# Scan stage: the skip term D u as diagonal matrix products, y copied from PSUM by ScalarE

**Trace summary.** One profiled execution on the slowest core, in us unless ns is written; L12 is line 12 of the kernel. 1 busy time (PEld: TensorE's weight loads), 2 busy tenths in 40 slices (PEclk: granted clock), 3 DMA queues, 4 the chain that ended last, 5 costly groups with the idle time before them and its releaser, 6 DMA issues. The chain is left out here.

```text
span 9310.7 us, 126662 instructions
## 1 busy us (share of the span) xinstructions
PE 7949.4 (85%) x35705; PEld 4952.9 (53%) x35705; DVE 6761.0 (73%) x8479; ACT 4380.2 (47%) x9386; POOL 5323.8 (57%) x2575
## 2 busy tenths in 40 slices
PE   7999999998777775888888888888888888789888
PEld 4666666665666552444444444444444444466666
DVE  3555555555588885999999999999999999833333
ACT  1222222222677763666665666656666666411111
POOL 0000000000688885888788878888787887655554
PEclk9999999999899986999999999999999999889999
DMA  5666565664333332433433333333333334255554
GB/s 137 149 152 151 145 160 143 146 159 112 86 94 99 96 96 73 90 85 83 94 84 85 92 84 84 92 84 92 86 84 84 93 82 95 74 129 136 132 136 127
DMA packets 698168, 1001.88 MB, mean 108 GB/s; under 512 B 436589, under 2 KB 565189, under 8 KB 674885
## 3 DMA queue, kind: packets, MB, share of 16 engines
q1 hardware_dynamic: 660294, 823.48, 36.4%
q10 hardware_dynamic: 31519, 131.36, 5.3%
q0 software_dynamic: 5632, 38.62, 1.8%
HBM read 819.89 MB, written 209.22 MB: 111 GB/s over the span
## 5 line engine op out<-in xcount | busy, mean ns | idle before, releaser
L1689 POOL TENSOR_TENSOR l_hc<-l_h,l_crep 128x1176 f32<-128x1176 f32 x1024 | 2531.7, 2477 | 846.6 <-DVE l_h L1728 437.4
L1497 PE MATMUL l_psum_y<-l_hc,l_ident 128*128 128x392 f32 x6168 | 2298.0, 518 | 87.4 <-DVE l_y L1739 82.0
L446 PE MATMUL l_psum_conv<-l_hi,l_toep 112*128 112x432 f16 (+8 forms) x7680 | 1999.7, 329 | 4.8 <-issue 3.6
L1497 PEld LDWEIGHTS l_psum_y<-l_hc,l_ident 128*128 128x128 f32 x6168 | 1225.3, 201 | 997.0 <-issue 153.9
L1728 DVE TENSOR_TENSOR_SCAN l_h<-l_decay,l_psum_dub 128x1179 f32<-128x1179 f32 x576 | 1502.7, 2609 | 53.5
L1593 ACT ACTIVATE l_decay<-l_delta,l_aneg 128x392 f32<-128x392 f32 x2313 | 1310.4, 611 | 1.2 <-POOL l_delta L1645 0.5
L446 PE MATMUL l_psum_conv<-l_lo,l_toep 112*128 112x432 f16 (+8 forms) x3840 | 1261.2, 328 | 0.0
L402 POOL DMA_DIRECT2D l_x<-in_x x32 | 16.6, 518 | 1983.2 <-DVEq L661 1929.1
L1712 DVE TENSOR_TENSOR l_psum_dub<-l_du,l_psum_b 128x1179 f32<-128x1179 f32 x768 | 1067.0, 1389 | 86.2 <-ACT l_du L1580 48.1
L951 POOL TENSOR_TENSOR l_acc<-l_acc,l_prod 96x1568 f32<-96x1568 f32 x256 | 900.6, 3520 | 198.1 <-ACT l_prod L1067 184.2
L446 PEld LDWEIGHTS l_psum_conv<-l_hi,l_toep 112*128 112x128 f16 x7680 | 761.2, 99 | 470.5 <-issue 9.9
(11 more groups left out here) (247 smaller groups left out, 13657.9 us busy)
## 6 DMA issues: line engine op xcount, KB each, us to landing
l_toep<-taps_l SPq DMA_DIRECT2D x384, 645.8 KB
l_crep<-bc_seq SPq DMA_DIRECT2D x1028, 196.0 KB, 3.6
l_toep<-copies SPq DMA_DIRECT2D x384, 154.0 KB
l_brep<-bc_seq SPq DMA_DIRECT2D x514, 98.0 KB, 3.2
l_x<-x ACTq DMA_DIRECT2D x33, 1344.0 KB, 14.6
out_dram<-l_out ACTq DMA_DIRECT2D x32, 1260.0 KB, 7.7
l_x<-x SPq DMA_DIRECT2D x132, 294.0 KB, 7.0
x<-l_xo SPq DMA_DIRECT2D x390, 98.0 KB, 2.4
```

Of the source, the lines that this page charges most:

```text
L446: last = mm(CV[j][:, i0 * B:(i0 + n) * B], rows_[:, r * PITCH:r * PITCH + OUT], img[:, p, i0 + d:i0 + d + n, c * B:(c + 1) * B], start=(d ...
L1497: last = mm(Yb[k][:, 0:TS], ident[:], hc[:, n % RING, k, :], start=(n == 0), stop=(n == NST - 1))
L1689: nc.gpsimd.tensor_tensor(hc[:, n % RING], h[:, n % 4, :, 1:TE], crep[:, q % CRING, n % CN, :].unsqueeze(1).to_broadcast([128, ND, TS]), A ...
```

**Old kernel.**

| | us |
|---|---|
| time, median of 3 | 9304.38 (9300.33 to 9315.34) |
| the profiled execution | 9312.37 |
| its span | 9310.7 |
| TensorE busy over the span | 7949.4 (85%) |
| VectorE busy | 6761.0 (73%) |
| GpSimd busy | 5323.8 (57%) |
| ScalarE busy | 4380.2 (47%) |

**Task.**

```python
def _selective_scan(x_in, delta, A, Bm, Cm, D):
    ...
    def step(h, inp):
        d_t, x_t, b_t, c_t = inp
        h = jnp.exp(d_t[..., None] * A) * h + (d_t * x_t)[..., None] * b_t[:, None, :]
        y_t = jnp.einsum('bdn,bn->bd', h, c_t)
        return (h, y_t)
    ...
    return y + x_in * D
proj = seq @ W_proj.T + b_proj
x_in = proj[..., :DIM]
...
y = _selective_scan(x_in, delta, A, Bm, Cm, D)
out = y @ W_out.T + b_out
```

**Patch.** A weight tile of three 128x128 diagonals with D on them is made once. TensorE multiplies u by it and adds it to the sum of the same step, after the sum of the fifth state (in the ninth turn of the loop over states). The finished sum is then copied from PSUM to y by ScalarE, in the fifth turn of the next step, where VectorE used to compute D u + sum. TensorE's first sum of a step waits for the copy of each chunk by itself, no longer for all three.

```diff
--- before.py
+++ after.py
@@ -1239,6 +1239,7 @@
         decay = sb("decay", [128, 4, ND, TE])
         h = sb("h", [128, 4, ND, TE])
         zero = sb("zero", [128, ND])
+        dmat = sb("d_diagonal", [128, ND, 128])
         gaps = sb("gaps", [128, H * (TAPS3.pitch - W)])
         state = sb("state", [128, NST, ND])
         hc = sb("hc", [128, RING, ND, TS])
@@ -1404,7 +1405,7 @@
 
             sp.sem_inc(stored, 96)
             sp.sem_inc(stat_stored, 32)
-            sp.wait_ge(ready, 13)
+            sp.wait_ge(ready, 16)
             load_gn(0)
             load(0, 0, 0)
             load(0, 1, 0)
@@ -1489,17 +1490,23 @@
                 pe.wait_ge(dub_done, at(i, j, NV, nth(n) + 1))
                 mm(Bb[:, 0:TE], sel[:, n, :], bcs[:, j % 2, :], start=True, stop=True).then_inc(b_done, 1)
 
+            def add_skip(i, j):
+
+                pe.wait_ge(p_kept, at(i, j, PREP, PREP))
+                for k in range(ND):
+                    mm(Yb[k][:, 0:TS], dmat[:, k, :], u[:, j % 2, k, :], start=False, stop=False)
+
             def add_state(i, j, n):
                 pe.wait_ge(hc_done, at(i, j, NST, n + RING + 1))
-                if n == 0:
-                    pe.wait_ge(ys_done, at(i, j + 1, ND))
                 for k in range(ND):
+                    if n == 0:
+                        pe.wait_ge(ys_done, at(i, j, ND, k + 1))
                     last = mm(Yb[k][:, 0:TS], ident[:], hc[:, n % RING, k, :], start=(n == 0), stop=(n == NST - 1))
                 last.then_inc(y_done, 1)
 
             pe.wait_ge(consts, 16 * 9)
             pe.sem_inc(y_done, RING - BACKLOG)
-            pe.wait_ge(ready, 13)
+            pe.wait_ge(ready, 16)
             for k in range(ND):
                 mm(Yb[k][:, 0:TS], ident[:], hc[:, 0, k, :], start=True, stop=False)
             for n in range(PREP):
@@ -1519,6 +1526,8 @@
                         if n == BACKLOG:
                             spread(i, j, n + 1)
                         add_state(i, *divmod(j * NST + n - BACKLOG, NST))
+                        if n == 8:
+                            add_skip(i, j)
                         if not pooled(n) and n != BACKLOG:
                             spread(i, *divmod(j * NST + n + 1 + pooled(n + 1), NST))
             for n in range(NST - BACKLOG, NST):
@@ -1556,6 +1565,13 @@
                     k = n - UGROUP
                     a_(u[:, j % 2, k, :], Pb[:, 0:TS], ACT.Identity, bias=vec[:, k, 0:1]).then_inc(p_kept, 1)
 
+            def finish_y(i, j):
+
+                act.wait_ge(y_done, at(i, j + 1, NST, RING))
+                act.wait_ge(out_done, at(i, j + 2, ND))
+                for k in range(ND):
+                    a_(ys[:, k, :], Yb[k][:, 0:TS], ACT.Copy).then_inc(ys_done, 1)
+
             def softplus(i, j):
 
                 act.wait_ge(p_kept, at(i, j, PREP, ND))
@@ -1599,7 +1615,7 @@
 
             act.wait_ge(consts, 16 * 9)
             a_(aneg[:], alog[:], ACT.Exp).then_inc(soft, 1)
-            act.wait_ge(ready, 13)
+            act.wait_ge(ready, 16)
             normalise(0, 0)
             for n in range(PREP):
                 keep(0, 0, n)
@@ -1615,6 +1631,8 @@
                     for n in range(NST):
                         if n > 0 or j > 0:
                             keep_state(i, *divmod(j * NST + n - 1, NST))
+                        if n == BACKLOG:
+                            finish_y(i, j - 1)
                         if not pooled(n + 3):
                             decays(i, *divmod(j * NST + n + 3, NST), 0)
                             decays(i, *divmod(j * NST + n + 3, NST), 1)
@@ -1635,6 +1653,7 @@
                         if pooled(n + 1):
                             for k in range(0 if fused(n) else 1, ND):
                                 decay_psum(i, j, n + 1, k)
+            finish_y(PAIRS, -1)
 
         @block.gpsimd
         def _(pool):
@@ -1732,12 +1751,6 @@
                             start = 0.0 if j == 0 else state[:, n, k:k + 1]
                             v.tensor_tensor_scan(h[:, n % 4, k, 1:TE], decay[:, nth(n) % 4, k, 1:TE], Db[:, k, 1:TE], start, ALU.mult, ALU.add).then_inc(h_done, 1)
 
-            def finish_y(i, j):
-
-                dve.wait_ge(y_done, at(i, j + 1, NST, RING))
-                for k in range(ND):
-                    v.scalar_tensor_tensor(ys[:, k, :], u[:, j % 2, k, :], vec[:, k, 3:4], Yb[k][:, 0:TS], ALU.mult, ALU.add).then_inc(ys_done, 1)
-
             def residual(i, j, k):
                 dve.wait_ge(p_done, q_out(i, j, k) + 1)
                 if k == 0:
@@ -1760,6 +1773,8 @@
 
             dve.wait_ge(soft, 1)
             v.tensor_scalar(aneg[:], aneg[:], -1.0, None, ALU.mult).then_inc(ready, 1)
+            for k in range(ND):
+                v.tensor_scalar(dmat[:, k, :], ident[:], vec[:, k, 3:4], None, ALU.mult).then_inc(ready, 1)
             v.tensor_tensor(b_dt[:], vec[:, :, 1], vec[:, :, 2], ALU.add).then_inc(ready, 1)
             v.memset(u[:, 1], 0.0).then_inc(ready, 1)
             v.memset(xc[:, 3], 0.0).then_inc(ready, 1)
@@ -1770,9 +1785,9 @@
             v.memset(gaps[:], 0.0).then_inc(ready, 1)
             v.memset(decay[:, :, :, 0], 0.0).then_inc(ready, 1)
             v.memset(bcs[:, :, 0], 0.0).then_inc(ready, 1)
-            dve.wait_ge(ready, 12)
+            dve.wait_ge(ready, 15)
             v.memset(bcs[0:2 * BROWS // 2, :, 0], 1.0).then_inc(ready, 1)
-            dve.wait_ge(ready, 13)
+            dve.wait_ge(ready, 16)
             dve.sem_inc(dub_done, 1)
             dve.sem_inc(h_done, 4 * ND)
             dve.sem_inc(out_done, 2 * ND)
@@ -1785,13 +1800,11 @@
                             statistics(i, j - 2)
                             if j == 1:
                                 image_statistics(i)
-                        if n == BACKLOG:
-                            finish_y(i, j - 1)
                         scan(i, j, n)
                         if n in ISSUE[PREP:]:
                             residual(i, j - 1, ISSUE.index(n) - PREP)
             statistics(PAIRS, -2)
-            finish_y(PAIRS, -1)
+            dve.wait_ge(stat_done, PAIRS * (STEPS + 1) + 1)
             for k in range(ND):
                 residual(PAIRS, -1, k)
             statistics(PAIRS, -1)
```

**Estimate beforehand.** The prediction took VectorE to bound the scan stage: 107 us off, some 10 us given back to small waits and DRAM loads, about 1 us of set-up, so 9304 - 96 = 9208 us, range 9170 to 9258.

**After the run.** The edit saved 0.95% of the run time.

The changed kernel takes 9209.56 us (median of 4 runs, 9200.82 to 9213.55); the kernel before took 9302.35 us in the same comparison. The ratio is 0.9905, with a 95% interval of 0.9891 to 0.9918.

A forecast was written before the change was run, and what follows sets the result against it.

The forecast's parts named there:

- some 10 us given back to small waits: Whole kernel: some 10 us of the 107 us lost again to small waits and to DRAM loads that get no faster.
- VectorE's work is the bound, and 107 us of it come off the time: Scan stage: VectorE is the bounding engine; three operations, a 1.68 us block, leave each of 64 steps, 107 us.
- TensorE comes forward as much as VectorE, so the wait at the eighth state stays as long: Each scan step: TensorE's 1.34 us wait for y goes, it gains about 1.6 us; VectorE's 1.39 us wait stays about as long.
- ScalarE has room, and the copies come early enough: Each scan step: three ScalarE copies, 587 ns each, about 1.7 us, start as soon as the fourth scan has ended.
- some 0.4 us: Each scan step: VectorE may wait this long for ScalarE's delayed later work, absorbed in its wait at the eighth state.
- The skip fits into TensorE's idle time at the ninth state: Ninth state of each step: six added passes, 2.05 us, expected to fit where TensorE waits 0.63 us for VectorE.

**Why the prediction met the time, and where its sum was wrong.**

The forecast was 9208 us, and 9209.56 was measured; the direction and the size were right. But the sum behind it was 107 us of VectorE's work taken away, some 10 us given back to small waits, and nothing anywhere else. The profiled spans say: 102.6 us less VectorE work in the scan stage, 14.4 us less waiting there where 10 us more had been forecast, 6.6 us less ahead of it, and 19.4 us more in the last stage, for which the sum had nothing. Two errors of some 20 us with opposite signs cancelled; that the forecast came within 2 us is luck. (The 6.6 us mean nothing: over the eight kernels that stretch took 3654 to 3664 us.)

**The main cause.** Two things set the pace of the scan stage, VectorE's work and the moment at which TensorE gets going in each step, and the change eased both. TensorE's part was shown alone: the old kernel with nothing but the wait for y split by chunk, so that TensorE starts after the first of three operations, took 9243.65 us, 60 of the 93 us of the whole change. TensorE's wait for y fell from 82.0 to 8.6 us there, and it started 1.07 us sooner in the median of the 64 steps. The rest of the change brought the other 34 us (9243.65 to 9209.56); in the scan stage it was 51 us, and the last stage gave 16 of them back. This rest is the three operations taken off VectorE, but also a further 0.4 us by which ScalarE's early copies bring TensorE forward; the two were not separated. It is not the arithmetic on TensorE: with the skip summed by TensorE and the copy left on VectorE, the scan stage took 4382.5 us, against 4382.8 with the split wait alone. Nor is VectorE's part worth much without TensorE's: with the operations gone from VectorE and TensorE held back by about 1.06 us a step, the scan stage took 4440.5 us, 8 us less than before the change, with VectorE as little busy as in the changed kernel (the whole kernel took 9331.05 us, as the last stage was 35 us longer). TensorE's granted clock over the scan stage went along with its start: 0.94 before, 0.95 with the split wait, 0.96 in the changed kernel, and 0.94 held back. How much of the gain is the earlier start and how much the faster passes behind it was not separated.

**VectorE's work is the bound, and 107 us of it come off the time: half right.** The work did leave (4199 to 4097 us in the scan stage), and no wait for the copies took its place. But once TensorE is released by chunk, taking 99 us more off VectorE (4196 to 4097 us) shortened the stage by 51 us, and VectorE's idle time rose from 187 to 235 us (19 us of it in waits for GpSimd's product, 14 in those for the decays). A busy share of 94% did not mean that the engine's work comes off one to one.

**TensorE comes forward as much as VectorE, so the wait at the eighth state stays as long: this step failed.** Taken over the scan stage the waits for these decays fell from 88.1 to 50.9 us, and with the split wait alone they fell to 37.3. I read the 1.39 us of waiting in one step and TensorE's 1.34 us of waiting for y as a pair that moves together. The timelines show them as one chain: y, TensorE's sums of the first states, its projections, ScalarE's read of them, ScalarE's decays, VectorE's scan. What is saved at its head came out at its end: with the wait split, TensorE came forward by some 68 us in all, and the scan stage shrank by 66.

**ScalarE has room, and the copies come early enough: right.** They took 497 ns each, not 587, and ran under VectorE's fifth product. The price of "some 0.4 us" for ScalarE's later work did not show: VectorE's wait for the first columns was 48.6 us in the scan stage, against 48.1 before, and nearly all of it is the one wait at the start of the stage.

**The skip fits into TensorE's idle time at the ninth state: right in the scan stage.** Without the three products the scan stage was 10.5 us shorter, of 113 us of TensorE's work, and two traces can differ by as much without them. The whole kernel was 25 us faster (9184.62 us), because the last stage shrank by 26 in the trace.

**What the sum did not have: the last stage.** It runs the same instructions in every kernel, and it took 1158.5 us before, 1162.1 with only the wait split, 1151.6 with the skip left out, but 1177.9 in the changed kernel, 1193.3 with TensorE held back, and 1183.2 and 1182.6 in two more kernels that have the skip. With the skip products moved out of the loop and issued once ahead of it, it took 1186.5. So the stage takes 1152 to 1162 us in the three kernels whose TensorE program ahead of it is short, and 1178 to 1193 us in the five with the added products, in the loop or not. In the changed kernel TensorE's weight loads sit idle 142.4 us of the last stage with nothing that the profile shows to wait for, against 121.8 before (142.2 and 122.0 in the kernels with the skip issued once and without it), and matmuls wait 10.5 us in that way, against none:

```profile
PEld l_psum_conv L2057 <- issue: 121.8, 44, 5.2
PEld l_psum_conv L2070 <- issue: 142.4, 55, 6.0
```

The trace has a trail of the cause. One of the DMA queues that carry instructions moves packets of 16,384 bytes; its row in the page of the kernel before (packets, MB, share), and in that of the changed one:

```profile
q8 instruction: 306, 5.01, 0.2%
q8 instruction: 307, 5.03, 0.2%
```

It is 306 in the three kernels with the short last stage and 307 in the five with the long one, and the one packet more comes ahead of the stage (251 packets started before it, against 250; 56 in it in all eight). Four times in the last stage of the changed kernel, some 220 us apart, three such packets start within 9 us, where otherwise 18 to 27 us lie between one and the next. Beside these four places its weight loads sit idle without a shown cause for 12 us in all, as here; in the kernel before, no such idle time over 1 us stands beside its own four groups:

```profile
8298.23 0.31 PEld L2070 LDWEIGHTS l_psum_conv<-l_hi,l_toep 120*120 120x120 f16 x2 [2.24 <-issue]
```

This fits a program that has moved against the packets in which it is fetched, so that a loop in the last stage has to wait for some of them. No run moved the program by a chosen amount, so that step is argued, not shown.

The Trainium skill, page "Runtime: NRT & Kernel Launch", section "Instruction fetch mechanics", says that each engine streams its program in blocks of 16 KiB, that crossing a block is mostly hidden, and that a taken branch to a block that is not at hand stalls. The trace agrees in the size, with 16,384 bytes a packet; that the idle time is such a stall would explain some 20 us more over 1158 us, and no run here shows the branch itself.

**What to carry to other kernels.**

When the busiest engine waits at times for a second one that is itself busy 84% of the stage, look for where that second engine starts late: a wait for a whole group of results, where the first of them would do, cost two thirds of what this change gained, and it is one line. Try the split wait by itself before moving work, and price the moved work in a kernel that has it. And compare the stages that a change does not touch: here some 20 us of the gain were lost in one that runs the same instructions, behind a longer TensorE program.

**What the hardware did that I had not expected.**

TensorE begins the first sums of a step at half its clock. One step of the kernel before, in windows; the granted clock is the column behind the five busy times:

```profile
6030.00:6035.20 5.20, 2.06 (x7) 0.87 (x5) 5.17 (x5) 3.62 (x10) 2.29 (x2) 1.00 1.04 240
6037.03:6040.40 3.37, 3.37 (x5) 1.82 (x6) 3.34 (x2) 3.08 (x4) 0.84 (x1) 0.50 0.53 170
6040.40:6042.80 2.40, 2.40 (x9) 1.33 (x8) 2.29 (x2) 2.29 (x5) 2.40 (x2) 1.00 0.17 54
```

TensorE had stood idle for 3.29 us for the fifth product and, behind its spread of B, 1.34 us for y; then it was granted 0.50 (1.2 GHz) for 3.4 us and 1.00 (2.4 GHz) after that. Twelve passes take 5.84 us there and 4.11 us later in the step. The same twelve took 5.6 to 7.2 us in each of the 64 steps of the kernel before, and 4.2 to 7.0 us in the changed kernel. So in this kernel an idle stretch of TensorE costs more than its own length: 1.7 us more in this step.

An operation of VectorE that reads two tiles in SBUF can be held up by GpSimd. In a run with three such operations added on VectorE to each step of the changed kernel, where the old ones had stood, they took 2.73 us in a step in which GpSimd's multiplication ran from 5186.92 to 5189.32:

```profile
5186.92 2.40 POOL L1709 TENSOR_TENSOR l_hc<-l_h,l_crep 128x1176 f32<-128x1176 f32 x1 [2.92 <-DVE l_h L1743]
...
5188.10 2.73 DVE L1806 SCALAR_TENSOR_TENSOR l_spill<-l_u,l_vec,l_x 128x392 f32<-128x392 f32 x3
```

The first of the three took 1647 to 1668 ns in every step, the other two 610 to 617. The old operation, one of whose inputs is in PSUM, took 614 to 623 ns in every step, beside the same work of GpSimd. The Trainium skill, page "SBUF — State Buffer", section "SBUF: two separate sides", says that such an operation and one of GpSimd exclude each other on a shared pair of ports; the trace agrees, with those 1647 to 1668 ns for the operation that starts beside GpSimd's.
